# A two-layer graph attention kernel: a third unit's MLP in split fp32r terms, some LayerNorm statistics on ScalarE, and new orders of work on every engine

### Which function is being tuned?

```python
def _gat_heads(x, adj, W, a):
    Wh = jnp.einsum('bnf,hfo->bhno', x, W)
    f1 = jnp.einsum('bhno,ho->bhn', Wh, a[:, :O])
    f2 = jnp.einsum('bhno,ho->bhn', Wh, a[:, O:])
    e = f1[:, :, :, None] + f2[:, :, None, :]
    e = jnp.where(e > 0, e, LEAKY_ALPHA * e)
    e = jnp.where(adj[None, None] > 0, e, NEG_INF)
    attn = jax.nn.softmax(e, axis=-1)
    return jnp.einsum('bhnm,bhmo->bhno', attn, Wh)
...
h = jnp.maximum(_layernorm(x, axis=-1), 0.0)          # x: (64, 128, 256)
h1 = jax.nn.elu(_gat_heads(h, adj, W_heads, a_heads))  # 4 heads of 256
h1 = jnp.transpose(h1, (0, 2, 1, 3)).reshape(B, N, -1)
out = jax.nn.elu(_gat_heads(h1, adj, W_out[None], a_out[None])[:, 0])
y = jnp.maximum(out @ w1 + b1, 0.0) @ w2 + b2 + out
y = (y - mean(y)) / jnp.sqrt(var(y) + LN_EPS) * ln_gamma + ln_beta
return x + y
```

### Which lines change?

The MLP of unit 2 is done in three fp32r terms too (SPLIT_UNITS 2 to 3). Unit 1 of layer 2 is finished on VectorE (ALONE 2 to 1). The moments of LayerNorm units 1 and 3 come from ScalarE, as a sum and a sum of squares. The warming matmuls go from 11 in one step to 9 and 2 in two steps. The stores run in the order 1, 0, 2, 3, 4, and the four orders of work are new.

```diff
--- before.py
+++ after.py
@@ -28,41 +28,41 @@
 
 UNITS1 = ((0, 1), (1, 1), (2, 2), (4, 2), (6, 2))
 UNITS2 = ((0, 2), (2, 2), (4, 2), (6, 1), (7, 1))
-ALONE = 2
-STORES = (0, 2, 1, 3, 4)
-SPLIT_UNITS = 2
+ALONE = 1
+STORES = (1, 0, 2, 3, 4)
+SPLIT_UNITS = 3
 BY_PE = 2
 FIRST_HEADS = (2, 3, 0, 1)
-WARM = (11,)
+WARM = (9,2)
 
 
 PE_ORDER = """
-    warm0@0 ab0@0 hT0@1 ab1@2 ab2@3 Q2@4 Q3 hT1@5 Q0@6 ab3@7 Q1 Q4@1 Q5 Q6@0 F0@2 F1@3 hT2@5 S0@6 F2@7 S1@1 hT3@2 S2@5
-    S3@6 hT4@3 Q7 F3@7 PT0@1 F4@2 S4@5 PT1@6 S5@3 W0@7 W1@1 PT2@6 W2@4 PT3@0 S6@5 W3@2 S7@6 G4@7 G5@0 G6@3 G7@1 Na0@7
-    Na1@5 W4@0 PT4@6 PT5@3 W5@1 W6@4 W7@2 G8@6 G9@3 Nb0 Nb1 G10@0 PT6@1 Na2@6 PT7@4 G11@3 Na3@1 G12@4 G13@0 R0@5 W8@3
-    W9@4 G14@5 W10@2 Nb2 G15@0 W11@3 Nb3 P2_0@4 W12@7 O0@5 W13@2 R1@0 Na4@4 W14@3 Na5@6 Nb4 P2_1@7 W15@0 Mb0@5 O1@1
-    Yi0@2 Ma0@7 Nb5 Na6@1 Na7@3 R2@7 Nb6 Nb7 Mb1@0 P2_2@4 R3@7 Ma1@6 R4@5 Y0 O2@0 Yi1@7 P2_3@4 Y1 O3@6 P2_4@5 Ma2@1
-    Mb2@3 O4@4 Yi2@0 Y2 Mb3@2 Ma3@5 Mb4@1 Yi3@3 Y3 Ma4@6 Yi4@4 Y4
+    warm0@0 hT0@0 ab0@1 ab1@2 Q2@3 hT1@4 ab2@5 Q3 Q0@6 ab3@7 Q1 Q6@0 Q4@1 Q5 F0@2 warm1@4 F1@4 hT2@5 S0@7 S1@2 hT3@4
+    Q7 F2@7 hT4@5 F3@2 S2@4 S3@3 PT0@7 F4@5 PT1@1 S4@4 S5@6 W0@2 W1@3 PT2@7 W2@1 PT3@0 S6@4 W3@5 S7@2 G4@7 G5@6 G6@0
+    G7@3 Na0@4 Na1@7 PT4@6 W4@0 W5@3 W6@1 PT5@5 W7@2 Nb0 PT6@6 Nb1 G8@0 G9@5 PT7@3 G10@1 G11@2 R0@6 G12@3 G13@4 Na2@6
+    Na3@0 Nb2 G14@5 W8@1 P2_0@7 G15@2 O0@7 W9@3 W10@1 W11@4 W12@5 Nb3 W13@3 R1@2 W14@1 Na4@4 Na5@7 Nb4 Nb5 W15@2 Ma0@5
+    R2@6 P2_1@0 Mb0@3 O1@1 Na6@7 Nb6 Na7@5 R3@0 P2_2@2 Nb7 Ma1@6 O2@1 P2_3@4 Mb1@0 R4@3 Yi0@2 Yi1@7 Y0 O3@6 Y1 Mb2@5
+    Ma2@0 Mb3@3 P2_4@4 Yi2@1 Yi3@6 Ma3@5 O4@0 Y2 Y3 Ma4@7 Mb4@4 Yi4@2 Y4
 """.split()
 ACT_ORDER = """
-    aH0 hTe0 whH0 whH1 whH2 whH3 hTe1 Qe0 Qe2 LNr2 Fh0 woH1 Fh1 hTe2 Su0 LNr3 Fh2 Se0 Su1 Su2 Su3 Se1 Fh3 Se2 Fh4 Se3
-    Hh2 Su4 PTe2 Wn1 We0 PTe3 We1 Se4 Su5 Wh1 Gh5 Su6 Hh3 Gh7 Su7 Se5 Wn2 Wn3 We2 We3 PTe4 Wh2 PTe5 Se6 We4 Wn5 Wh3
-    We5 Wh4 Wn6 We6 Se7 Gh9 Gh10 Wn7 PTe7 fh0 We7 Wh6 Gh11 Gh13 Ru0 Wn9 We8 We9 Re0 Wh8 Nh0 Wn10 Wh9 We10 Gh15 Wn11
-    We11 Wn12 Wh10 We12 Oe0 Nh2 Ru1 Re1 We13 Wn14 Wn15 We14 We15 Wh13 Oe1 Wh14 Mae0 Wh15 Nh4 Ru2 Nh5 fh1 Re2 Mbe0 rh0
-    Ru3 Re3 Mae1 Ru4 rh1 Re4 Nh6 On2 Nh7 Oe2 P2e3 Yn0 Oe3 P2e4 Mae2 Mbe2 On4 Oe4 Yn1 Mbe3 Mae3 Mbe4 Mae4
+    aH0 LNs1 hTe0 whH0 whH1 hTe1 whH2 LNs3 LNr2 Fh0 woH0 Fh1 LNr3 Su0 hTe2 Su1 Se0 Fh2 Se1 Su2 Fh3 Qe0 Su3 Se2 Se3 Su4
+    Fh4 Wn0 We0 PTe2 We1 PTe3 Su5 Se4 Su6 Wh1 Wn2 Gh5 Gh6 Wn3 We2 Gh7 woH3 We3 Hh4 PTe4 Se5 Su7 Wn5 We4 Se6 Se7 We5
+    Wn6 Wh4 Wn7 We6 PTe6 We7 Wh5 PTe7 Wh6 Gh8 Ru0 Gh9 Wh7 Gh12 Re0 Nh1 Gh14 P2e0 Gh15 We8 On0 fh1 Wn9 We9 Wn10 Wh9
+    Wn11 We10 Oe0 We11 Wn12 We12 Wh10 Ru1 We13 Wh11 Wn14 Re1 We14 Wh14 Nh5 We15 P2e1 Ru2 Re2 Oe1 Ru3 Re3 P2e2 Nh6 rh0
+    Nh7 Mbe1 Ru4 Oe2 Re4 oh2 On3 Oe3 Mbe2 Mae2 rh2 Yn0 On4 Oe4 Mbe3 Mbe4 Mae4
 """.split()
 DVE_ORDER = """
-    LNs0 LNr0 aL0 LNs1 wa0 LNr1 wa1 wa2 wa3 wa4 wa5 LNs2 wa6 wa7 LNb2 waS0 MK0 LNs3 Fl0 LNs4 LNb3 woH0 Fl1 Sm0 LNb4
-    woH2 Fl2 LNr4 hTe3 Sr0 Sm1 Sm2 hTe4 Sr1 Fl3 Sm3 PTe0 PTe1 Sr2 Qe1 Qe3 woH3 Sr3 Fl4 Wn0 PTl2 Sm4 Wv0 PTl3 woL1 Wh0
-    Wv1 Gh4 Sr4 Gl4 Gl5 Gh6 Sm5 Gl6 Gl7 woL2 Sr5 Sp5 Sm6 Wv2 Hl3 Wv3 Hh4 Wn4 PTl4 PTl5 Wl2 Sr6 Sm7 Wv4 Wv5 Gh8 Wh5 Gl8
-    Wv6 Sr7 Nd0 Gl9 PTe6 PTl6 Nd1 PTl7 Gl10 Nh1 Gl11 Gh12 Gl12 Wv7 Gl13 Rm0 Wh7 Wn8 Wv8 Gh14 Rr0 Wv9 Gl14 Wv10 Rp0
-    Gl15 xb1 P2e0 Nd2 Nd3 Wv11 xb3 On0 Wl10 Wv12 Wh11 Rm1 Wl11 Wn13 Ov0 Wh12 Rr1 Nh3 Rp1 Wv13 oh0 ol0 Nd4 P2e1 Wl12
-    On1 Ov1 Wv14 Nd5 oh1 Wv15 Wl14 ol1 Wl15 Rm2 Nd6 Rr2 Rp2 Nd7 Mbe1 P2e2 Rm3 Rr3 ob1 Rm4 rl1 Rp3 Yst0 Rr4 Rp4 Ov2
-    Ynb0 On3 ob2 Yst1 Ov3 Ynb1 Ov4 Yst2 ob4 Yc2 Yst3 Ye2 Yc3 Yst4 Yc4 Ye3 Ye4
+    LNs0 LNr0 aL0 wa0 LNr1 wa1 wa2 wa3 wa4 wa5 wa6 LNs2 wa7 waS0 LNb2 LNs4 MK0 Fl0 LNb3 LNb4 Fl1 Hh2 LNr4 Sm0 hTe3 Sm1
+    Qe1 Sr0 Fl2 hTe4 Qe2 Sr1 woH1 Sm2 Fl3 Sm3 PTe0 PTe1 Sr2 whH3 Qe3 Sr3 woH2 Sm4 Wn1 Fl4 Wv0 PTl2 PTl3 Wh0 Sm5 Wv1
+    Wl0 Hh3 Gh4 Sr4 Gl4 Gl5 Gl6 Sp4 Gl7 Wv2 Wh2 Wv3 Sm6 Wl2 Sr5 Wn4 PTl4 Wh3 Sm7 Wl3 Hl3 Sr6 Wv4 PTe5 PTl5 Sr7 Wv5 Nd0
+    Nd1 Wv6 Wv7 PTl6 PTl7 Nh0 Gl8 Gl9 Wl7 Gh10 Gl10 Rm0 Gh11 fh0 Rr0 Gl11 Rp0 Gh13 xb2 Wn8 Gl12 fl0 Wv8 Wh8 Gl13 Gl14
+    Wv9 Gl15 Nd2 Wv10 xb3 Nd3 Wv11 Ov0 Wv12 Wn13 Wh12 Rm1 Wl11 Nh2 Nh3 Rr1 Wv13 Wh13 Rp1 oh0 Wv14 Nd4 Nd5 Wn15 Mae0
+    Wv15 Wl13 Wh15 Rm2 On1 Rr2 Ov1 Nd6 Rp2 Nh4 oh1 ol1 Rm3 Mbe0 Rr3 Rp3 Mae1 Nd7 On2 rh1 P2e3 Rm4 Ov2 Rr4 ob2 Yst0 Rp4
+    Ov3 Yst1 Ynb0 Yc1 P2e4 rl2 Ye1 Mae3 Ov4 Yst2 Yst3 Yc2 Yc3 Ye2 Yst4 Ye3 Yc4 Ye4
 """.split()
 POOL_ORDER = """
-    LNp0 LNp1 whL0 whL1 LNp2 LNp3 LNp4 Sp0 woL0 Sp1 whL2 Sp2 Sp3 Hl2 whL3 Wl0 Wl1 Sp4 woL3 Wl3 Wl4 Sp6 Wl5 Sp7 Hl4 xb0
-    xb2 fl0 Wl6 Wl7 Wl8 Wl9 ob0 Wl13 xb4 fl1 rl0 Yp0 Yg0 Yp1 ob3 Yo0 Yp2 Yg1 Yp3 Yo1 Yp4
+    LNp0 LNp1 whL0 whL1 LNp2 LNp3 LNp4 Hl2 woL0 Sp0 Sp1 woL1 Sp2 Sp3 whL2 whL3 Wl1 woL2 woL3 Sp5 Sp6 xb0 Sp7 Hl4 Wl4
+    Wl5 Wl6 Wl8 Wl9 xb1 fl1 Wl10 ob0 Wl12 xb4 ol0 Wl14 Wl15 ob1 rl0 rl1 ol2 Yp0 ob3 Yp1 Yg0 ob4 Yo0 Yp2 Yp3 Yp4
 """.split()
 ORDERS = {"pe": PE_ORDER, "act": ACT_ORDER, "dve": DVE_ORDER, "pool": POOL_ORDER}
 
@@ -123,6 +123,7 @@
         pick_f2 = sb("pick_f2", [P, H, P], F32R)
         picks = sb("picks", [P, 2 * H])
         half_power = sb("half_power", [P, GP])
+        eps = sb("eps", [P, 1])
         idle_in = sb("idle_in", [P, 2 * PN], BF16)
 
 
@@ -217,8 +218,8 @@
             sem(t) for t in ("a_rounded", "a_split", "a_spread", "wa_dots", "wa_ready", "q_mm"))
 
 
-        ln_stats, ln_aggr, ln_var, ln_rstd, ln_bias, ln_scaled = (
-            sem(f"ln_{t}") for t in ("stats", "aggr", "var", "rstd", "bias", "scaled"))
+        ln_stats, ln_aggr, ln_rstd, ln_bias, ln_scaled, ln_mean, ln_squares, eps_ready = (
+            sem(f"ln_{t}") for t in ("stats", "aggr", "rstd", "bias", "scaled", "mean", "squares", "eps"))
         ht_mm, f_mm, f_high, f_low = (sem(t) for t in ("ht_mm", "f_mm", "f_high", "f_low"))
 
 
@@ -241,8 +242,8 @@
         def of_each(name, *engines):
             return {e: sem(f"{name}_by_{e}") for e in engines}
 
-        ln_relu, ht_copied, q_copied, pt_copied, g_high, w_neg, n_copied, p2_copied, o_neg = (
-            of_each(t, "act", "dve") for t in ("ln_relu", "ht_copied", "q_copied", "pt_copied", "g_high", "w_neg",
+        ln_var, ln_relu, ht_copied, q_copied, pt_copied, g_high, w_neg, n_copied, p2_copied, o_neg = (
+            of_each(t, "act", "dve") for t in ("ln_var", "ln_relu", "ht_copied", "q_copied", "pt_copied", "g_high", "w_neg",
                                                "n_copied", "p2_copied", "o_neg"))
         ma_relu, mb_relu, wheads_high, wout_high, h_high, h1_high, ffn_high, o_high, relu_high = (
             of_each(t, "act", "dve") for t in ("ma_relu", "mb_relu", "wheads_high", "wout_high", "h_high", "h1_high",
@@ -717,6 +718,22 @@
                     end = act.activation(h_by_chunk(b), x_by_chunk(b), ACT.Relu, bias=nbias1[:, b:b + 1], scale=rstd1[:, b:b + 1])
                 end.then_inc(ln_relu["act"], 1)
 
+            def ln_moments(n):
+                act.wait_ge(x_loaded[n], 16)
+                first, count = UNITS1[n]
+                for g in range(first, first + count):
+                    act.activation(h_f[:, g, :], x_in[:, g, :], ACT.Identity, scale=1.0 / F, accum_out=mv1[:, g, 0:1]).then_inc(ln_mean, 1)
+                    means.append(g)
+                    act.wait_ge(ln_mean, len(means))
+                    act.activation(h_f[:, g, :], x_in[:, g, :], ACT.Square, scale=-1.0, bias=mv1[:, g, 0:1], accum_out=mv1[:, g, 1:2]
+                                   ).then_inc(ln_squares, 1)
+                act.wait_ge(ln_squares, len(means))
+                act.wait_ge(eps_ready, 1)
+                act.activation(graphs(ve1, UNITS1[n]), graphs(mv1, UNITS1[n])[:, :, 1], ACT.Identity, scale=1.0 / F, bias=eps[:, 0:1]
+                               ).then_inc(ln_var["act"], 1)
+
+            means = []
+
             def turned_h(n):
                 wait_turned_h(act, n)
                 act.activation(*turned_h_parts(n), ACT.Relu if n < GP else ACT.Copy).then_inc(ht_copied["act"], 1)
@@ -841,7 +858,7 @@
                 value, place, _ = split_relu(n)
                 act.activation(place, value, ACT.Copy).then_inc(relu_high["act"], 1)
 
-            run(ACT_ORDER, {"LNr": ln_out, "hTe": turned_h, "Fh": score_rows, "Su": leaky, "Se": exps, "PTe": probs,
+            run(ACT_ORDER, {"LNs": ln_moments, "LNr": ln_out, "hTe": turned_h, "Fh": score_rows, "Su": leaky, "Se": exps, "PTe": probs,
                             "aH": a_round, "Qe": projected, "Hh": h_split, "Gh": attended, "Wn": elu_neg, "We": elu_exps, "Nh": projected2, "Ru": leaky2,
                             "Re": exps2, "P2e": probs2, "On": o_neg_part, "Oe": o_exps, "Mae": lambda u: mlp_relu(u, 0), "Mbe": lambda u: mlp_relu(u, 1), "Yn": y_normal,
                             "whH": wheads_split, "woH": wout_split, "Wh": elu_split, "fh": ffn_split, "oh": o_split,
@@ -855,21 +872,22 @@
                 dve.wait_ge(ready, n)
```

(19 more changed lines are left out.)

### What did one profiled run look like?

How to read it: one execution, slowest core, us unless ns; L and a number is a source line. 1 busy time by engine, 2 the same in 40 slices (tenths; PEclk the granted TensorE clock), 3 DMA queues, 4 the chain that set the end, 5 groups by cost and what they waited for, 6 DMA issues and landing times.

```text
span 108.3 us, 2222 instructions; the slowest of 8 cores (107.0 to 108.3 us)
## 1 busy us (share of the span) xinstructions
PE 101.2 (93%) x718; PEld 91.4 (84%) x718; DVE 93.8 (87%) x269; ACT 73.6 (68%) x202; POOL 52.2 (48%) x56
## 2 busy tenths in 40 slices
PE   5999999999999999999999999999999999999900
PEld 2357688889997999999999999999999999999600
DVE  5789999979999999999987967999869788887970
ACT  2414679999899999896854983672547858787100
POOL 5223805098778900499994360004072260286950
PEclk9999999999999999999999999999999999999995
DMA  2999996700000000000000000000000000001154
GB/s 60 142 240 330 334 213 148 129 0 3 0 0 0 6 0 0 0 0 0 6 0 0 3 0 6 0 0 0 0 3 6 0 0 0 0 0 61 45 190 103
DMA packets 5536, 5.49 MB, mean 51 GB/s; under 512 B 900, under 2 KB 4868, under 8 KB 5524
## 3 DMA queue, kind: packets, MB, share of 16 engines
q1 hardware_dynamic: 5504, 5.31, 19.3%
q10 hardware_dynamic: 20, 0.03, 0.1%
HBM read 4.29 MB, written 1.05 MB: 49 GB/s over the span
## 4 chain that ended last, share of the span: by engine, by line
PE 82%; DMA 6%; DVE 3%; SPq 2%; ACT 2%; issue 1%; DVEq 0%
PE bank L497 10%; PE bank L489 9%; PE bank L490 9%; PE bank L491 9%; PE bank L613 7%; PE bank L614 7%; PE bank L615 7%; DMA z<-in_L_gnn_W_heads_dram 6%; PE bank L645 3%; PE bank L583 3%; PE bank L564 3%; PE bank L684 3%; PE bank L692 2%; PE bank L539 2%; ACT wheads_h L812 2%; PE bank L524 1%
## 5 line engine op out<-in xcount | busy, mean ns | idle before, releaser
L1199 POOL TENSOR_TENSOR h_l<-elu_out,h_h 128x512 fp32r<-128x512 f32 x10 | 12.9, 1296 | 16.6 <-ACT h_h L827 13.9
L613 PE MATMUL bank<-wout_h,h_h 128*128 128x256 f32 x64 | 18.3, 286 | 0.0
L614 PE MATMUL bank<-wout_l,h_h 128*128 128x256 f32 x64 | 18.0, 281 | 0.0
L615 PE MATMUL bank<-wout_h,h_l 128*128 128x256 f32 x64 | 17.9, 280 | 0.0
L489 PE MATMUL bank<-g_h,wheads_h 128*128 128x256 f32 x48 | 13.9, 289 | 0.0
L491 PE MATMUL bank<-g_h,wheads_l 128*128 128x256 f32 x48 | 13.4, 279 | 0.0
L490 PE MATMUL bank<-g_l,wheads_h 128*128 128x256 f32 x48 | 13.4, 279 | 0.0
L1164 POOL TENSOR_TENSOR rstd<-ve,half_power 128x2 f32<-128x2 f32 (+1 forms) x10 | 6.9, 691 | 12.4 <-DVE ve L867 12.3
L739 ACT ACTIVATE z<-z,z_shift 128x128 f32<-128x128 f32 x32 | 12.5, 406 | 0.0
L999 DVE SCALAR_TENSOR_TENSOR elu_out<-elu_exp,bank 128x512 f32<-128x512 f32 x16 | 10.8, 680 | 1.6 <-ACT elu_exp L764 1.6
L613 PEld LDWEIGHTS bank<-wout_h,h_h 128*128 128x128 f32 x64 | 12.0, 188 | 0.2
(11 more groups left out here) (151 smaller groups left out, 305.0 us busy)
## 6 DMA issues: line engine op xcount, KB each, us to landing
z<-in_L_gnn_W_heads_dram SPq DMA_DIRECT2D x4, 256.0 KB, 6.2
elu_out<-in_L_gnn_W_out_dram SPq DMA_DIRECT2D x2, 512.0 KB, 9.4
x_in<-in_x_dram SPq DMA_DIRECT2D x3, 256.0 KB, 7.2
out_dram<-z SPq DMA_DIRECT2D x3, 256.0 KB, 2.8
w_f<-in_L_gnn_w_dram SPq DMA_DIRECT2D x2, 256.0 KB, 9.3
x_in<-in_x_dram SPq DMA_DIRECT2D x2, 128.0 KB, 2.8
ao_all<-in_L_gnn_a_out_dram SPq DMA_DIRECT2D x1, 256.0 KB, 10.7
out_dram<-z SPq DMA_DIRECT2D x2, 128.0 KB, 2.9
```

The source lines that it names most:

```text
L613: pe.matmul(psum, h1_h[:, p % 2, head, o, cols], wo_h[:, k, :], start=(k == 0), stop=False)
L614: pe.matmul(psum, h1_h[:, p % 2, head, o, cols], wo_l[:, k, :], start=False, stop=False)
L615: mm = pe.matmul(psum, h1_l[:, p % 2, head, o, cols], wo_h[:, k, :], start=False, stop=(k == KH - 1))
L1199: pool.tensor_tensor(place, value, high_part.bitcast(F32), ALU.subtract).then_inc(done["pool"], 1)
```

### What were the times without the change?

| | before |
|---|---|
| median of 3 runs | 109.85 us (109.83 to 109.92) |
| the profiled execution | 110.17 us |
| its span on the slowest core | 108.3 us |
| busy: TensorE, VectorE, ScalarE, GpSimd | 101.2, 93.8, 73.6, 52.2 us |
| chain of waits: share of TensorE, DMA, VectorE | 82%, 6%, 3% |
| output transfer, issue to landing (128 KB) | 2.9 us |

### What happened to the run time?

The edit cost 1.0% of the run time.

The changed kernel takes 110.71 us (median of 7 executions, 110.49 to 112.03) against 109.89 us for the kernel before, executed beside it. The ratio is 1.010, with a 95% interval of 1.007 to 1.013: it is 1% slower. The profiled execution took 110.94 us, and its slowest core spans 109.2 us (108.3 us before).

A forecast was written before the change was run, and what follows sets the result against it. The prediction took TensorE to set the time once the weights have landed. Split MLP, earlier copy, warming and tail summed as 109.85 - 0.63 - 0.3 + 0.2 + 0.1 = 109.2 us, range 108.5 to 110.1 us.

The forecast's parts named there:

- Where TensorE is busy without a hole, only what makes it wait counts: Once weights have landed, a removed matmul counts nearly in full, other engines' work only where TensorE waits for it.
- The way to a slower kernel that the prediction named: Unit 2's roundings and subtractions make TensorE wait 0.6 us before each MLP matmul; front gives nothing; about 110.5 us.
- A saving of 0.63 us from the third split MLP: Unit 2's two MLP layers: fp32 at 1.73 and 1.74 us become twelve fp32r matmuls at 1.42 us each layer.
- A saving of 0.3 us from the earlier copy of hT1: Front, ScalarE: moving two weight roundings readies the copy about 1.1 us earlier; TensorE still busy, so 0.3 us counted.
- A charge of 0.2 us for the two warming matmuls: Mid-front, TensorE: two added matmuls cost about 0.4 us if they fill no hole; 0.2 us charged.
- A charge of 0.1 us in a tail that keeps its form: Tail: last output matmul now follows both MLP halves of its unit, copied in turn on ScalarE; 0.1 us charged.

### Why was the prediction wrong?

The prediction said 109.2 us (108.5 to 110.1) and faster at 69%; the kernel takes 110.71 us against 109.89 and is 1% slower.

**The main cause.** VectorE instructions were held up by GpSimd instructions at two places, and TensorE came to wait for VectorE at both. At 18.2 us the ReLU of one LayerNorm output took 1.39 us in place of 0.43 across a GpSimd subtraction; with the two VectorE steps swapped, so that it runs first, it takes 0.43 us and the attention starts 0.66 us earlier. At 98.9 us the second instruction that ends unit 1 took 1.52 us in place of 0.48 across GpSimd's multiply by gamma; with that multiply cut to 2 of 256 columns the last matmul ends 0.62 us earlier. With both mended, and the warming put back, the kernel takes 109.48 us, 1.23 us less, and its ratio to the kernel before is 0.998 (0.995 to 1.001).

**Where TensorE is busy without a hole, only what makes it wait counts.** This sentence of the prediction holds. The step that failed is the next one: its sum set new waits of TensorE for the other engines at zero, but for 0.1 us in the tail. I had read that TensorE was busy for 10 us of 10, and took its slack against the others as given, though new orders on all engines deal that slack anew. The runs showed two waits in its place, 0.61 us for the score rows and 0.67 us ahead of the second MLP matmul of unit 3. The way to a slower kernel that the prediction named came near in its number only: it had two waits of 0.6 us each and a time of 110.5 us. It placed them ahead of the two MLP matmuls of unit 2, in the chain of roundings; they stood at the front and one unit further on, and the cause was not the length of VectorE's work but its collision with GpSimd. That the sizes agree is luck. No row that the prediction used could show the collision, as the prices there are means. The trace of the kernel before could: at 46.7 us a VectorE rounding of 0.42 us took 1.20 us across a GpSimd subtraction, with TensorE not waiting.

**A saving of 0.63 us from the third split MLP.** It is 0.44 us: from the first attention matmul to the end of the last matmul TensorE took 76.84 us with the split, in the kernel with the multiply by gamma cut, and 77.28 us in a kernel without the split; neither has the wait ahead of the second MLP matmul of unit 3. The forecast priced each layer by one group of twelve matmuls at 1.42 us; the mean over the two such groups in the kernel before is 1.52 us. And in the changed kernel the split gave even this back. With it taken out again, and all else left, the last matmul ended 0.27 us earlier and the time (110.93 us, ratio 1.008) cannot be told from that of the changed kernel (1.010): the split's 0.69 us subtraction stands on VectorE ahead of the ending of unit 1 and moved it into GpSimd's multiply.

**A saving of 0.3 us from the earlier copy of hT1, the transposed input of unit 1.** Hardly any of it came. The wait of about 0.3 us for that copy is gone, but the next step, the score rows of the first unit, starts at 14.41 us (14.45 before): it waits 0.47 us for the vector that VectorE folds out of the weights, which is ready at 14.2 us, 0.2 us later than before.

**A charge of 0.2 us for the two warming matmuls.** They cost nothing that reached the attention: with them taken out of mid-front the second score rows come 0.43 us sooner, but the way from the first score rows to the attention stays at 12.14 us. What the prediction did not see is the other half of the edit, 9 matmuls in place of 11 at the start. With 9, one core of eight ended 1.0 us or more behind the median core in 12 of 35 executions, with 11 in 4 of 49. In the one profile that shows it best TensorE's clock was at 0.50 from 7.6 to 11.0 us on a core that spans 109.3 us, beside one of 107.5 us. That the clock is behind the other late cores is not shown, and on the median time of the changed kernel the old warming made no difference that the intervals show (110.59 us against 110.71). But such late cores hid the gain of the run that mended the front: its median core was 0.5 us shorter and its time, 111.02 us, no better.

**A charge of 0.1 us in a tail that keeps its form.** The wait ahead of the last output matmul grew from 0.40 to 0.66 us, so the term was 0.26 us. The new orders cost TensorE another 0.29 us between the first attention matmul and the last output matmul that no term held and no run took apart (with the same matmuls as before 77.28 us in place of 76.73, less that 0.26). And the form did change, to the good: the last three stores are issued 1.2 and 1.0 us apart, where before they came 0.7 and 0.4 us apart, and the span ends 2.3 us behind VectorE's last instruction and not 3.0. So TensorE's 1.18 us and VectorE's 1.48 us of delay cost only 0.8 us of span. With unit 1 finished by ScalarE and GpSimd again this was lost, and the kernel took 111.85 us.

### What carries over to other kernels?

When VectorE and GpSimd both work out of SBUF, look in the timeline for the same VectorE instruction at two prices: the dear ones lie across a GpSimd instruction, and it is their place in the order, not their number, that must be changed where another engine waits for them. An engine that is never idle has slack against the others that a new order spends; ask of each saved microsecond on it which engine must now be ready earlier. And where the metric is the slowest of eight cores, watch the spread of the cores beside the median: a gain of 0.5 us in the median core did not show in the time while one core ended 1.1 to 1.4 us behind it.

### What did the runs show of the hardware that was not expected?

- Both held VectorE instructions ended about 0.3 us after the GpSimd one: 1.39 us for a 0.43 us ReLU issued 0.60 us into a 1.70 us subtraction, 1.52 us for a 0.48 us multiply-add issued 0.05 us into a 1.29 us multiply. A ReLU that reads PSUM was not held: 0.35 us (0.34 us elsewhere) from 97.95 us on, across a 1.30 us multiply that began at 97.76 us.
- The GpSimd side loses too: the subtraction took 1.70 us instead of 1.27 with the swap made, with VectorE's two scalings (L907, 0.72 us from 17.41 us on) lying across its start at 17.56 us.
- In one execution with two warming matmuls fewer at the start (0.86 us of work) the full clock came for good at 10.2 and 11.0 us on two cores, and at 4.2 to 7.1 us on the others. One of the two had been granted it from 4.2 to 7.6 us and lost it, after a wait of 0.78 us.
- The end of the span lies 2.1 to 2.5 us behind the last VectorE instruction when the stores before it are about 1 us apart, and 3.1 to 3.3 us on six of eight cores of the kernel before, where three stores are issued within 1.1 us. The other two cores there issue theirs as close and end 2.3 us behind, so the distance alone does not settle it.
